# Cross attentions of a decoder kernel: three copies of value products on another engine, products in another order, a projection in two banks

## The diff under test

VectorE instead of ScalarE copies the value products of groups 1, 2 and 3 (the second to the fourth) from PSUM; group 0 stays on ScalarE. Group 2's first two blocks of products go a step sooner in TensorE's list, which becomes (in words of the lists): step 12, products 2(0), step 13, products 2(1), max_turn 7, step 14. It was: step 12, step 13, products 2(0), max_turn 7, products 2(1), step 14. On VectorE, after the last maximum, come: copy 1, normalise 1, copy 2, copy 3, normalise 2, normalise 3. In the projection each of the two tiles has a bank and a semaphore count of its own.

```diff
@@ product_steps
         if c.kind == "cross":
-            late = {0: 1, 1: 1.1} if g == c.groups - 2 else {}
-            products += [(first + late.get(kt, kt), g, (kt,)) for kt in range(c.key_tiles)]
+            products += [(first + kt, g, (kt,)) for kt in range(c.key_tiles)]
@@ dve_order
-    _, turns = product_steps(c)
+    products, turns = product_steps(c)
     late = step_key(c, c.steps - 1)
+    if c.kind == "cross":
+        at += [(min(step_key(c, t), late + 0.001 * t) + 0.0001, ("evacuate", g)) for g, t in {g: t for t, g, _ in products}.items() if g >= 1]
+        at += [(min(step_key(c, t), late + 0.001 * t) + 0.0002, ("normalise", g)) for t, g in turns if g >= 1]
+        turns = turns[:1]
     at += [(min(step_key(c, t), late + 0.001 * t) + 0.0001 + c.turn_lag, ("normalise", g)) for t, g in turns]
@@ act_order
-        at += [(min(step_key(c, t), late + 0.001 * t) + 0.15, ("evacuate", g)) for g, t in last.items()]
+        at += [(min(step_key(c, t), late + 0.001 * t) + 0.15, ("evacuate", g)) for g, t in last.items() if g < 1]
@@ project_query
                 for j in range(TILES):
-                    last = nc.tensor.matmul(bank(0)[:, j * P:(j + 1) * P], xT[:, j * P:(j + 1) * P], w, start=True, stop=True)
-                last.then_inc(query[k]["mm"], 1)
+                    nc.tensor.matmul(bank(1 if j else 0)[:, 0:P], xT[:, j * P:(j + 1) * P], w, start=True, stop=True)\
+                        .then_inc(query[k]["mm"], 1)
@@ split_query_dve
-                dve.wait_ge(J["mm"], r + 1)
                 for j in range(TILES):
-                    nc.vector.scalar_tensor_tensor(f_q[:, j, :], bank(0)[:, j * P:(j + 1) * P], rs[:, j:j + 1],
+                    dve.wait_ge(J["mm"], TILES * r + j + 1)
+                    nc.vector.scalar_tensor_tensor(f_q[:, j, :], bank(1 if j else 0)[:, 0:P], rs[:, j:j + 1],
                                                    bias_q[:, 0 if k == "c0" else 1, :], ALU.mult, ALU.add).then_inc(J["f"], 1)
@@ attention_dve
+                    elif what == "evacuate":
+                        dve.wait_ge(A["av"], g0 + i + 1)
+                        if i >= 2:
+                            dve.wait_ge(A["o_tp"], g0 + i - 1)
+                        nc.vector.tensor_copy(av_sb[:, i % 2, :], av_bank(c, i)).then_inc(A["av_ev"], 1)
```

More of the change, by code:

```diff
@@ L1196, in attention_act @@
                             act.wait_ge(A["o_tp"], g0 + i - 1)
-                        nc.scalar.activation(av_sb[:, i % 2, :], av_bank(c, i), ACT.Copy)\
-                            .then_inc(A["av_ev"], 1)
+                        nc.scalar.activation(av_sb[:, i % 2, :], av_bank(c, i), ACT.Copy).then_inc(A["av_ev"], 1)
             def tail_act(k, r=0):
```

## The program it belongs to

```python
x = x + _L0_attn_ref(_layernorm(x), ...)            # "a0"
x = x + _L0_xattn_ref(_layernorm(x), ctx_768, ...)  # "c0"
x = x + _L0_ffn_ref(_layernorm(x), ...)             # "f1"
x = x + _L1_attn_ref(_layernorm(x), ...)            # "a1"
x = x + _L1_xattn_ref(_layernorm(x), ctx_768, ...)  # "c1"
x = x + _L1_ffn_ref(_layernorm(x), ...)             # "f2"

# cross attention
q = (x @ Wq + bq).reshape(B, N, 16, 8)
k = (y @ Wk + bk).reshape(B, M, 16, 8)
v = (y @ Wv + bv).reshape(B, M, 16, 8)
attn = softmax(einsum('bnhd,bmhd->bhnm', q, k) / sqrt(8))
out = einsum('bhnm,bmhd->bnhd', attn, v)
```

## Where the time went without the edit

| | |
|---|---|
| median of 3 runs | 195.05 us (194.84 to 197.24) |
| the profiled execution | 194.32 us; span of its slowest core 192.5 us (page: 192.4 us) |
| spans of the 8 cores | 191.7 to 192.5 us |
| busy share: TensorE, VectorE, ScalarE, GpSimd | 87%, 62%, 66%, 42% |
| chain that ended last: TensorE, VectorE, ScalarE | 60%, 26%, 9% |
| granted TensorE clock in all 40 slices | 9 tenths or more |

### One profiled run, no edit

How to read it: one execution, slowest core, us unless ns; L and a number is a source line. 1 busy time by engine, 2 the same in 40 slices (tenths; PEclk the granted TensorE clock), 3 DMA queues, 4 the chain that set the end, 5 groups by cost and what they waited for, 6 DMA issues and landing times.

```text
span 192.4 us, 4047 instructions; the slowest of 8 cores (191.7 to 192.5 us)
## 1 busy us (share of the span) xinstructions
PE 167.7 (87%) x1505; PEld 99.7 (52%) x1522; DVE 118.5 (62%) x321; ACT 126.1 (66%) x221; POOL 81.6 (42%) x194
## 2 busy tenths in 40 slices
PE   7889889889988798999979996789867989999983
PEld 2466567567756554445448563334335544444552
DVE  5698887773346698785172657432756987832341
ACT  3276687458636739868539597996847388785560
POOL 8168888149892055235950002839500332210000
PEclk9999999999999999999999999999999999999999
DMA  4932000025995800000000000027300000000001
GB/s 63 278 120 14 0 8 4 6 82 120 227 212 118 249 17 0 3 0 3 3 2 3 0 0 0 0 85 131 34 0 3 2 2 0 3 3 3 0 0 34
DMA packets 7715, 8.82 MB, mean 46 GB/s; under 512 B 3465, under 2 KB 5705, under 8 KB 7689
## 3 DMA queue, kind: packets, MB, share of 16 engines
q1 hardware_dynamic: 6473, 5.88, 12.3%
q0 software_dynamic: 992, 2.36, 5.9%
q10 hardware_dynamic: 224, 0.26, 0.9%
HBM read 7.48 MB, written 0.98 MB: 44 GB/s over the span
## 4 chain that ended last, share of the span: by engine, by line
PE 60%; DVE 26%; ACT 9%; issue 4%; DVEq 0%
PE ps L689 12%; DVE mx L1482 9%; PE ps L643 6%; PE ps L616 5%; ACT probs L1184 4%; PE ps L491 3%; PE ps L1027 3%; PE ps L807 2%; PE ps L859 2%; PE ps L631 2%; PE ps L657 2%; PE ps L729 2%; PE ps L865 2%; PE ps L875 1%; PE ps L592 1%
## 5 line engine op out<-in xcount | busy, mean ns | idle before, releaser
L1184 ACT ACTIVATE probs<-ps 128x1024 f32<-128x1024 f32 (+3 forms) x51 | 45.6, 907 | 14.2 <-PE ps L667 8.3
L1482 DVE TENSOR_REDUCE mx<-ps 128x1 f32<-128x512 f32 x64 | 40.3, 684 | 8.5 <-PE ps L616 6.7
L491 PE MATMUL ps<-mask_qk,identb 128*128 128x512 bf16 x88 | 22.0, 379 | 0.4 <-issue 0.2
L616 PE MATMUL ps<-ks_c,qc 128*128 128x512 bf16 x56 | 19.9, 386 | 2.4 <-DVE mx L1482 2.0
L408 POOL CAST nat<-mx 128x4 bf16<-128x4 f32 x16 | 3.2, 202 | 43.2 <-DVE mx L1482 43.2
L689 PE MATMUL ps<-probs,v_c 128*32 128x256 f32 x256 | 19.2, 389 | 0.3
L643 PE MATMUL ps<-qc,ks_c 128*128 128x256 bf16 x128 | 19.3, 273 | 0.0
L1498 DVE RECIPROCAL rden<-ps 128x8 f32<-128x8 f32 x20 | 4.1, 205 | 23.6 <-PE ps L807 23.3
L643 PEld LDWEIGHTS ps<-qc,ks_c 128*128 128x128 bf16 x128 | 11.3, 98 | 5.1 <-issue 1.6
L491 PEld LDWEIGHTS ps<-mask_qk,identb 128*128 128x128 bf16 x93 | 9.2, 100 | 7.7 <-issue 0.4
L616 PEld LDWEIGHTS ps<-ks_c,qc 128*128 128x128 bf16 x64 | 5.8, 96 | 13.7 <-DVE mx L1482 9.3
(11 more groups left out here) (315 smaller groups left out, 379.7 us busy)
## 6 DMA issues: line engine op xcount, KB each, us to landing
chk<-ctx_all SPq DMA_DIRECT2D x1, 1344.0 KB, 18.1
ks_c<-parts_k_c POOLq DMA_DIRECT2D x8, 128.0 KB, 4.7
chk<-x_all SPq DMA_DIRECT2D x1, 1024.0 KB, 11.7
parts_k_c<-parts_ck POOLq DMA_DIRECT2D x2, 384.0 KB, 3.1
f2w<-w_f SPq DMA_DIRECT2D x1, 576.0 KB, 5.1
f1w<-w_f SPq DMA_DIRECT2D x1, 512.0 KB, 6.1
ks_c<-parts_k_c POOLq DMA_DIRECT2D x8, 64.0 KB, 6.8
rows<-bias_rows SPq DMA_DIRECT2D x1, 320.0 KB, 4.9
```

Of the source, the lines that this page charges most:

```text
L491: nc.tensor.matmul(bank(b), identb[:, :], mask_qk[:, :, :].rearrange("p a b -> p (a b)"), start=True, stop=True)
L616: return nc.tensor.matmul(o, pair_of(h)[base:base + n, qt * P:(qt + 1) * P], k_stack[k][base:base + n, h * SC:(h + 1) * SC], start=True, s ...
L1184: nc.scalar.activation(to, what_in, ACT.Exp, scale=SCALE, bias=eps_col[:, 2:3] if c.kind == "hyper" else 0.0).then_inc(A["exp"], 1)
L1482: return nc.vector.tensor_reduce(mx[:, f:f + 1], src, AX.X, ALU.max, negate=True)
```

## Timing with the edit

New time over old: 1.0248, so slower.

The changed kernel took 199.97 us (199.56 to 200.21), the kernel before 195.05 us: 1.0248 times as long, 95% interval 1.0204 to 1.0292. It is slower by 4.9 us, where 195.4 us had been forecast.

What follows compares the result with a forecast made beforehand. The prediction took TensorE to bound the second half of each cross attention, its chain running through matmuls almost without a gap. Terms -0.6 + 0.9 + 0.1 = +0.4 us on 195.05 gave 195.4 us, range 194.5 to 196.0.

Steps and rivals of the forecast that it cites:

- its copy holds nothing up: Second group's copy, moved to VectorE: claimed to cost nothing, VectorE having finished its maxima when that group's products end.
- The turn of maxima: Last turn, then step 14 waiting for ScalarE's copy with no products between: TensorE stands about 0.45 us, +0.9 us for both.
- The projection: Projection's two tiles: first scaled while TensorE computes the second, 0.30 us off the path per cross attention, -0.6 us for two.
- The copies: Fourth group's copy, on the path: 0.39 us on ScalarE, 0.44 us on VectorE; two times at most 0.05 us, +0.1 us.
- the prediction's three terms: Projection -0.6 us, TensorE's stand ahead of step 14 +0.9 us, fourth group's slower copies +0.1 us; sum +0.4 us.
- The way named to the other side: Earlier products let copy of maxima and step 14 overlap; only projection's gain less slower copies is left: 194.6 us.

## Review

### Why the prediction was wrong

**The main cause.** VectorE runs its work up to the last maximum of the second cross attention inside a conditional block (the usual branch, and a rare one for other data). The change put VectorE's copy of group 1 on the path, as the first thing that VectorE does behind the end of that block. Leaving the block cost VectorE 1.7 to 2.0 us, in which the copy, and with it TensorE's next products, waited; and on most cores TensorE, having stood, then ran at half its clock through the steps behind. Both together are 3.9 us of the 4.9: with the block's end put one instruction later, behind the copy, the same kernel took 196.1 instead of 199.97 us. The earlier products make the copy more urgent: in the kernel before, two steps of scores (0.54 and 0.61 us) lay between group 1's last products and group 2's first, and now one does; no run separates this from the copy's move to VectorE. By medians:

| from | to | step | us |
|---|---|---|---|
| 194.96 | 194.47 | copies on VectorE with the block's end behind the first of them, projection in two banks, first products a step sooner (not decided: ratio 0.9946 to 1.0014) | -0.5 |
| 194.47 | 196.10 | last turn of maxima behind the second products | +1.6 |
| 196.10 | 197.67 | copy of group 1 behind the block's end, TensorE kept busy | +1.6 |
| 197.67 | 199.97 | TensorE idle there, and its clock fallen | +2.3 |

**The step that failed: "its copy holds nothing up".** The prediction put the second group's copy at no cost, since it took VectorE to be free once its maxima were done, as they indeed were, at 170.38 us, with the products done at 170.44. But the copy began at 172.38: the step put at nothing cost 3.9 us with all that hung on it. The code shows the reason: what follows the last maximum is issued behind the end of the conditional block. In the kernel before, the same way out was there and could not be seen. This is VectorE's next instruction after the last maximum in its timeline:

```profile
173.20 0.21 DVE L1498 RECIPROCAL rden<-ps 128x8 f32<-128x8 f32 x1 [3.33 <-PE ps L807]
```

Its 3.33 us of idle time is put down to TensorE, which came last; the way out lies under it. So the idle time looked like room for a copy, and was not free at its start. That the block's end is what costs, not the copy or the new order, was shown from the other side: in the kernel before, with nothing changed but the block's end put between maxima 13 and 14, a gap of 2.15 us appeared there and the kernel took 198.69 us.

The Trainium skill, "Runtime: NRT & Kernel Launch", section "Instruction fetch mechanics", says that a taken branch to code outside of the engine's present instruction window has to fetch it by DMA before going on. The traces agree as far as they reach: a packet on the profile's "instruction" queue moves near the block's end wherever that lies, 0.2 to 0.3 us into the gap in the kernels that show one. That VectorE waits for such a transfer is argued, not shown: a second packet comes 2.2 to 2.5 us later, when VectorE has gone on, and whose they are the profile doesn't say.

**The clock, which the prediction left out.** Core 3's TensorE was granted 1.00 until it stood for 2.0 us, and 0.50 afterwards; scores of a step took 0.97 us, and 0.54 us on a core that kept its clock. With eight spare matmuls put in that stand, and the copy as late as ever, all cores kept 1.00 and the kernel took 197.67 us: the clock's share is 2.3 us, more than the stand's own 1.6. The Trainium skill, "TensorE: Matmul & The Clock Gate", section "Part 1: The HAM clock gate", has the two levels and the gate that follows TensorE's activity; this trace agrees, 1.00 and 0.50. Not every core fell: two with a gap of 1.78 us on VectorE kept their clock, while three with 1.73 to 1.78 us lost it, so the length of the gap alone does not tell which. Since the slowest core counts, some falling is enough.

**The turn of maxima: right mechanism, too small.** The last turn of the maxima on TensorE is followed by ScalarE's copy, for which step 14 waits. The prediction gave 0.9 us for TensorE's stand between the turn and step 14, 0.45 us in each attention. The stand is there: with group 1's copy early, step 14 waits 0.46 us from the turn's end to the scores. But what the new order costs is more: from the start of step 12 to the last copy, the chain of the first attention took 7.19 us in the kernel before and 7.83 us in the changed one, 0.64 us more. In the second, with the block's end behind the copy, it took 7.72 us for 7.08, again 0.64. With the turn back ahead of the products the stretches were 7.20 and 7.06 us, and the kernel took 194.47 instead of 196.1 us; in the second attention step 14's scores (0.54 for 0.61 us) and the turn (0.11 for 0.23) shrank with the stand. So the term was 1.3 us and not 0.9; the 0.3 us that the medians have beyond it isn't traced, and the spread of the runs may make it.

**The projection: right size, but lost where TensorE's clock is low.** Forecast: 0.3 us in each attention, by scaling the first tile while TensorE computes the second. In the first, the maxima began 6.18 us behind the start of the norm instead of 6.52 (58.50 to 64.68, and 58.47 to 64.99): 0.34 us gained, and the same on all eight cores. In the second it depends on six matmuls between the projection and the transposes that only keep TensorE busy. On cores whose clock stayed at 1.00 there, they take 1.5 us, VectorE's split sets the time, and the maxima began 6.18 us behind the norm instead of 6.51: the same gain. On the two cores whose chains are shown here and in the rows, the clock was 0.50 there; the six took 2.7 us and ended behind the split, and the maxima began 6.65 us behind the norm, before and after. So on the changed kernel's slowest core nothing came of it in the second attention: the prediction's rows came from a core whose chain did not contain that wait.

**The copies.** The last one takes 0.43 to 0.44 us in the chain on VectorE and took 0.39 us on ScalarE: the 0.05 us that was forecast for each attention. With the sizes that the chains show, the prediction's three terms add up to 1.0 us (-0.34 + 1.28 + 0.1), and with the block's end moved the kernel was 1.1 us slower than before.

**The way named to the other side**, 194.6 us because products that come earlier let the copy of maxima and step 14 overlap, did not happen, since the order itself opened the stand. With the turn ahead of the products and the block's end behind the copy, the kernel did take 194.47 us.

### What to carry to other kernels

Idle time of an engine is room only if its releaser is the only thing in it: before work is moved there, look in the code for the end of a conditional block, whose cost a longer wait hides. Work on the path belongs ahead of such an end, and the end itself under a long wait for another engine. Where TensorE will stand, count its clock too: here stands of 1.7 to 2.0 us cost more by the clock than by themselves, and spare matmuls in that time took this part away.

### What the runs showed of the hardware

- Leaving a conditional block cost VectorE 1.7 to 2.0 us ahead of the copy and 2.1 to 2.4 us between two maxima.
- In one execution a stand of TensorE of 1.7 to 2.0 us was followed by half the clock on six of eight cores. By medians of runs the stand cost less (1.6 us) than the clock (2.3 us).
- Six matmuls of 128x512 took 1.5 us at a clock of 1.00 and 2.7 us at 0.50, which decided whether 0.33 us gained on VectorE reached the path.
